# Two of the four causal mask pieces of a step go through ScalarE and GpSimd, and the program's steps are put in a new order

## What was changed

`MASKED`, the number of banks of a `mask` step that DVE takes, goes from three to two. ACT copies the other two banks, one after the other, each as its own instruction with its own signal. One GpSimd select then covers both, 1024 columns instead of 512. `ORDER` is a new list with the same computing steps; other banks are claimed, and the place of steps against each other changes nearly everywhere, in the two later blocks as well. At the start `q_high` and `q_bias` come ahead of `kv_high` and `kv_bias`. `KEEP_BUSY` has other places and 66 multiplications in sum instead of 74.

```diff
@@ -47,7 +47,8 @@
 PAIR = 2
 BLOCK = PAIR * HD
 PAIRS_A = HEADS // PAIR
-MASKED = PAIRS_A - 1
+MASKED = PAIRS_A - 2
+COPIED = PAIRS_A - MASKED
 GK_SLOTS, ATT_SLOTS = 2, 2
 
 
...
@@ -59,119 +60,118 @@
-    ("ids", 0, 0, 0), ("spread", 0, 0, 0, 0), ("ids", 1, 0, 0), ("spread", 1, 0, 0, 1), ("kv_high", 0, 0, 0),
-    ("hot", 0, 0, 0), ("look", 0, 0, 0, 2), ("hot", 1, 0, 0), ("look", 1, 0, 0, 3), ("embed", 0, 0, 0),
-    ("kv_bias", 0, 0, 0, 4), ("stats", 0, 0, 0), ("pow", 0, 0, 0), ("xn", 0, 0, 0), ("kv_low", 0, 0, 0),
-    ("q_high", 0, 0, 0), ("embed", 1, 0, 0), ("q_bias", 0, 0, 0, 5), ("turn", 0, 0, 0, 6), ("q_add", 0, 0, 0),
-    ("high", 0, 0, 0), ("low", 0, 0, 0), ("stats", 1, 0, 0), ("kv", 0, 0, 0, 7), ("pow", 1, 0, 0),
...
-    ("state", 1, 0, 0, 0), ("floor", 0, 0, 0), ("norm", 0, 0, 0), ("sum", 0, 0, 0, 4), ("mask", 1, 0, 0),
-    ("chain", 0, 0, 0), ("qk", 1, 0, 1, 6, 7, 1, 5), ("unit", 0, 0, 0, 3), ("state_low", 1, 0, 0),
-    ("unit_out", 0, 0, 0), ("wo", 0, 0, 0, 2), ("av", 1, 0, 0, 4), ("mask", 1, 0, 1), ("av", 1, 0, 1),
-    ("av", 1, 0, 2), ("av", 1, 0, 3), ("apply", 1, 0, 0), ("head_bias", 0, 0, 0, 5), ("norm", 1, 0, 0),
-    ("sum", 1, 0, 0, 3), ("wo_out", 0, 0, 0), ("stats", 0, 1, 0), ("pow", 0, 1, 0), ("floor", 1, 0, 0),
...
-    ("sum", 0, 1, 0, 3), ("q_out", 1, 1, 0), ("state", 1, 1, 0, 4), ("qk", 1, 1, 0, 6, 0, 5, 2), ("chain", 0, 1, 0),
-    ("mask", 1, 1, 0), ("w_low", 0, 2, 0), ("unit", 0, 1, 0, 1), ("qk", 1, 1, 1, 3, 7, 2, 6), ("unit_out", 0, 1, 0),
-    ("av", 1, 1, 0, 0), ("mask", 1, 1, 1), ("wo", 0, 1, 0, 5), ("wo_out", 0, 1, 0), ("av", 1, 1, 1), ("av", 1, 1, 2),
-    ("av", 1, 1, 3), ("state_low", 1, 1, 0), ("apply", 1, 1, 0), ("norm", 1, 1, 0), ("stats", 0, 3, 0),
-    ("pow", 0, 3, 0), ("sum", 1, 1, 0, 1), ("xn", 0, 3, 0), ("turn", 0, 3, 0, 6), ("high", 0, 3, 0),
...
+    ("ids", 0, 0, 0), ("spread", 0, 0, 0, 0), ("ids", 1, 0, 0), ("q_high", 0, 0, 0), ("hot", 0, 0, 0),
+    ("spread", 1, 0, 0, 1), ("look", 0, 0, 0, 2), ("hot", 1, 0, 0), ("look", 1, 0, 0, 3), ("q_bias", 0, 0, 0, 4),
+    ("embed", 0, 0, 0), ("stats", 0, 0, 0), ("pow", 0, 0, 0), ("embed", 1, 0, 0), ("kv_high", 0, 0, 0),
+    ("xn", 0, 0, 0), ("kv_low", 0, 0, 0), ("turn", 0, 0, 0, 5), ("stats", 1, 0, 0), ("kv_bias", 0, 0, 0, 6),
+    ("high", 0, 0, 0), ("low", 0, 0, 0), ("pow", 1, 0, 0), ("xn", 1, 0, 0), ("kv", 0, 0, 0, 7), ("q_add", 0, 0, 0),
...
+    ("mask", 1, 0, 0), ("chain", 0, 0, 0), ("state_low", 1, 0, 0), ("qk", 1, 0, 1, 5, 4, 2, 6),
+    ("biases_low", 0, 0, 0), ("floor", 1, 0, 0), ("unit", 0, 0, 0, 7), ("unit_out", 0, 0, 0), ("av", 1, 0, 0, 3),
+    ("mask", 1, 0, 1), ("wo", 0, 0, 0, 0), ("av", 1, 0, 1), ("av", 1, 0, 2), ("av", 1, 0, 3), ("apply", 1, 0, 0),
+    ("head_high", 0, 0, 0), ("head_bias", 0, 0, 0, 1), ("norm", 1, 0, 0), ("wo_out", 0, 0, 0), ("stats", 0, 1, 0),
+    ("pow", 0, 1, 0), ("xn", 0, 1, 0), ("sum", 1, 0, 0, 2), ("turn", 0, 1, 0, 7), ("chain", 1, 0, 0),
+    ("unit", 1, 0, 0, 6), ("high", 0, 1, 0), ("low", 0, 1, 0), ("f1", 0, 0, 0, 5), ("unit_out", 1, 0, 0),
...
+    ("q_out", 1, 1, 0), ("qk", 1, 1, 0, 7, 4, 0, 3), ("unit", 0, 1, 0, 2), ("mask", 1, 1, 0),
+    ("qk", 1, 1, 1, 1, 6, 7, 0), ("unit_out", 0, 1, 0), ("wo", 0, 1, 0, 4), ("av", 1, 1, 0, 3), ("av", 1, 1, 1),
+    ("mask", 1, 1, 1), ("state_low", 1, 1, 0), ("av", 1, 1, 2), ("av", 1, 1, 3), ("apply", 1, 1, 0),
+    ("norm", 1, 1, 0), ("wo_out", 0, 1, 0), ("stats", 0, 3, 0), ("pow", 0, 3, 0), ("sum", 1, 1, 0, 2),
+    ("xn", 0, 3, 0), ("turn", 0, 3, 0, 1), ("high", 0, 3, 0), ("low", 0, 3, 0), ("f1", 0, 1, 0, 7),
...
 ]
-KEEP_BUSY = {("spread", 0, 0, 0): 6, ("look", 0, 0, 0): 1, ("kv_bias", 0, 0, 0): 3, ("kv", 0, 0, 0): 4,
-             ("kv", 0, 0, 1): 2, ("qk", 1, 0, 1): 4, ("unit", 0, 0, 0): 4, ("wo", 0, 0, 0): 2, ("sum", 1, 0, 0): 2,
-             ("unit", 1, 0, 0): 5, ("f2", 1, 0, 0): 1, ("turn_v", 0, 1, 0): 4, ("state", 1, 1, 0): 3,
-             ("sum", 1, 1, 0): 6, ("f1", 0, 1, 0): 4, ("turn", 0, 4, 0): 13, ("head", 0, 0, 0): 4,
-             ("f1", 1, 1, 1): 6}
+KEEP_BUSY = {("spread", 0, 0, 0): 5, ("look", 0, 0, 0): 1, ("q_bias", 0, 0, 0): 1, ("turn", 0, 0, 0): 8,
+             ("kv_bias", 0, 0, 0): 4, ("kv", 0, 0, 0): 1, ("qk", 1, 0, 1): 3, ("unit", 0, 0, 0): 1,
+             ("turn", 0, 1, 0): 5, ("turn_v", 0, 1, 0): 1, ("kv", 1, 1, 0): 1, ("state", 1, 1, 0): 2,
+             ("unit", 0, 1, 0): 2, ("sum", 1, 1, 0): 4, ("f1", 0, 1, 0): 3, ("turn", 0, 4, 0): 14,
+             ("head", 0, 0, 0): 4, ("f1", 1, 1, 2): 3, ("f1", 1, 1, 3): 3}
...
@@ -456,7 +456,7 @@
         elif step == "qk":
             for g in range(PAIRS_A):
                 out.append(("bank", ("qk", s, l, j, g), *(
-                    (att_made[s], MASKED * (2 * l + j) + g + 1) if g < MASKED else (att_copied, mask_at[s, l, j]))))
+                    (att_made[s], MASKED * (2 * l + j) + g + 1) if g < MASKED else (att_copied, COPIED * (mask_at[s, l, j] - 1) + g - MASKED + 1))))
         elif step == "av" and j == 0:
             out.append(("bank", ("av", s, l), av_made[s], 2 * l + 2))
         elif step == "sum":
@@ -545,9 +545,9 @@
                 .then_inc(ln_rstd[s], 1)
         elif step == "mask":
 
-            pool.wait_ge(att_copied, mask_at[s, l, j])
+            pool.wait_ge(att_copied, COPIED * mask_at[s, l, j])
             scores_of_pair = att[uses.place["att", s, l, j]][:, :, PAIR * MASKED:, :]
-            pool.affine_select(scores_of_pair, scores_of_pair, [[0, 2], [0, PAIR], [1, P]], ALU.is_ge, 0.0,
+            pool.affine_select(scores_of_pair, scores_of_pair, [[0, 2], [0, PAIR * COPIED], [1, P]], ALU.is_ge, 0.0,
                                base=1 - P, channel_multiplier=1).then_inc(att_selected, 1)
 
     def vector_setup(dve):
@@ -856,10 +856,11 @@
                 for n in range(STREAMS):
                     act.wait_ge(x_step[n], 1)
             uses.wait_free(act, ("att", s, l, j))
-            act.wait_ge(p_qk[s], 2 * J * l + PAIRS_A * j + MASKED + 1)
-            act.activation(att[uses.place["att", s, l, j]][:, :, PAIR * MASKED:, :],
-                           bank("qk", s, l, j, MASKED)[:].rearrange("p (n r t) -> p n r t", n=2, r=PAIR), ACT.Copy)\
-                .then_inc(att_copied, 1)
+            for g in range(MASKED, PAIRS_A):
+                act.wait_ge(p_qk[s], 2 * J * l + PAIRS_A * j + g + 1)
+                act.activation(att[uses.place["att", s, l, j]][:, :, PAIR * g:PAIR * g + PAIR, :],
+                               bank("qk", s, l, j, g)[:].rearrange("p (n r t) -> p n r t", n=2, r=PAIR), ACT.Copy)\
+                    .then_inc(att_copied, 1)
 
         elif step == "vT_out":
```

More of the change, by code:

```diff
@@ L67 @@
[L67 to L76, removed]
@@ L82 @@
-    ("av", 1, 0, 2), ("av", 1, 0, 3), ("apply", 1, 0, 0), ("head_bias", 0, 0, 0, 5), ("norm", 1, 0, 0),
-    ("sum", 1, 0, 0, 3), ("wo_out", 0, 0, 0), ("stats", 0, 1, 0), ("pow", 0, 1, 0), ("floor", 1, 0, 0),
-    ("xn", 0, 1, 0), ("turn", 0, 1, 0, 6), ("high", 0, 1, 0), ("chain", 1, 0, 0), ("low", 0, 1, 0),
-    ("unit", 1, 0, 0, 7), ("unit_out", 1, 0, 0), ("f1", 0, 0, 0, 1), ("wo", 1, 0, 0, 2), ("gelu", 0, 0, 0),
-    ("wo_out", 1, 0, 0), ("f1", 0, 0, 1, 4), ("f1", 0, 0, 2, 0), ("gelu", 0, 0, 1), ("stats", 1, 1, 0),
@@ L87 @@
[L87 to L101, removed]
@@ L107 @@
-    ("av", 1, 1, 3), ("state_low", 1, 1, 0), ("apply", 1, 1, 0), ("norm", 1, 1, 0), ("stats", 0, 3, 0),
-    ("pow", 0, 3, 0), ("sum", 1, 1, 0, 1), ("xn", 0, 3, 0), ("turn", 0, 3, 0, 6), ("high", 0, 3, 0),
-    ("low", 0, 3, 0), ("f1", 0, 1, 0, 3), ("f1", 0, 1, 1, 7), ("f1", 0, 1, 2, 2), ("f1", 0, 1, 3, 5),
-    ("floor", 1, 1, 0), ("chain", 1, 1, 0), ("gelu", 0, 1, 0), ("gelu", 0, 1, 1), ("unit", 1, 1, 0, 0),
-    ("f2", 0, 1, 0, 4), ("unit_out", 1, 1, 0), ("wo", 1, 1, 0, 6), ("wo_out", 1, 1, 0), ("stats", 1, 3, 0),
@@ L112 @@
[L112 to L121, removed]
@@ L122 @@
-    ("w_int", 0, 0, 0), ("xn", 1, 4, 0), ("gram_low", 0, 1, 0), ("t1_even", 0, 0, 0), ("t1_odd", 0, 0, 1),
-    ("t1_even", 0, 0, 1), ("turn", 1, 4, 0, 7), ("keys", 0, 0, 0, 6), ("high", 1, 4, 0), ("keys_out", 0, 0, 0),
-    ("b_low", 0, 0, 0), ("keys", 0, 0, 1, 5), ("keys_out", 0, 0, 1), ("r", 0, 0, 0, 0, 4), ("r", 0, 0, 1, 1, 3),
-    ("w_low", 0, 3, 0), ("low", 1, 4, 0), ("r_high", 0, 0, 0), ("r_high", 0, 0, 1), ("head", 1, 0, 0, 7),
-    ("r_low", 0, 0, 0), ("head", 1, 0, 1, 6), ("head_out", 1, 0, 0), ("head_out", 1, 0, 1), ("t1", 0, 1, 0, 5, 0),
@@ L142 @@
-    ("b_low", 1, 0, 1), ("r_low", 1, 0, 0), ("r", 1, 1, 0, 1, 7), ("r", 1, 1, 1, 6, 2), ("b_turn", 0, 1, 0, 5),
-    ("r_low", 1, 0, 1), ("b_turn", 0, 1, 1, 0), ("m", 1, 0, 0, 4), ("b_high", 0, 1, 0), ("b_low", 0, 1, 0),
-    ("m", 1, 0, 1), ("b_high", 0, 1, 1), ("r_high", 1, 1, 0), ("b_low", 0, 1, 1), ("b_up", 0, 0, 0, 3),
-    ("r_high", 1, 1, 1), ("r_low", 1, 1, 0), ("r_low", 1, 1, 1), ("b_gate", 0, 0, 0, 5), ("b_gate", 0, 1, 0, 0),
-    ("silu", 0, 0, 0), ("silu", 0, 1, 0), ("m", 1, 1, 0, 1), ("b_gate", 0, 2, 0, 7), ("hid", 0, 0, 0),
@@ L147 @@
```

(75 more changed lines are left out.)

72 lines of the change are left out of this document (51 added, 21 removed).

## The computation

```python
def _scan_attn(x, ...):
    q, k, v = ...                                # (x @ W + b), 8 heads of 16
    k = _causal_fft_conv(sb, k)
    v = _causal_fft_conv(sb, v)
    Z = jnp.einsum('bhsd,bhse->bhsde', v, k)
    gl = Z.reshape(Bx, H, Sx, HD * HD) @ gk + gb
    gates = (jax.nn.relu(gl) ** 2 + EPS)[..., None]
    cum_gZ = jnp.cumsum(gates * Z, axis=2)       # causal: the sum over earlier tokens
    cum_g = jnp.cumsum(gates, axis=2)
    attn = cum_gZ / (cum_g + EPS)
    o = jnp.einsum('bhsd,bhsde->bhse', q, attn)
    o = o / jnp.maximum(jnp.linalg.norm(o, axis=3, keepdims=True), EPS)
    return o.transpose(0, 2, 1, 3).reshape(Bx, Sx, Dx) @ ok + ob

for i in range(L):                               # L = 2 layers, D = 128
    x = x + _scan_attn(_ln(x), ...)
    x = x + gelu(_ln(x) @ ff1_k[i] + ff1_b[i]) @ ff2_k[i] + ff2_b[i]
h = _ln(x) @ out_k + out_b                       # 256 wide
h = h + _L0_attn_ref(_layernorm(h), ...)         # einsum k,v -> kv; q @ kv; @ W_o.T
h = h + _L0_ffn_ref(_layernorm(h), ...)          # (silu(x @ wg.T) * (x @ wu.T)) @ wd.T
```

## Baseline

| what | value |
| --- | --- |
| median of 3 runs | 250.83 us |
| time of the profiled execution | 250.75 us |
| its span, slowest core | 248.9 us (the cores: 246.3 to 248.9) |
| PE busy | 236.3 us, 95% of the span |
| DVE, ACT, POOL busy | 149.0, 98.1, 45.7 us |
| multiplications of zeros (L1727) | 148 rows, 21.6 us busy, the last at 125.4 us |
| PE busy from 140 to 240 us | 100.0 of 100 us |
| granted PE clock | 0.999 of full speed on this core |

### Profiler output for the unedited kernel

The page is one execution under the profiler, slowest core; times in us unless marked ns, Lnnn a source line. Parts: engine busy times, 40 slices in busy tenths (PEclk is TensorE's granted clock), DMA queues, the critical chain, the costliest instruction groups (busy, mean ns, idle before and its releaser), DMA issues.

```text
span 248.9 us, 5592 instructions; the slowest of 8 cores (246.3 to 248.9 us)
## 1 busy us (share of the span) xinstructions
PE 236.3 (95%) x2260; PEld 209.4 (84%) x2260; DVE 149.0 (60%) x407; ACT 98.1 (39%) x190; POOL 45.7 (18%) x46
## 2 busy tenths in 40 slices
...
DMA packets 3706, 11.85 MB, mean 48 GB/s; under 512 B 353, under 2 KB 1761, under 8 KB 3042
## 3 DMA queue, kind: packets, MB, share of 16 engines
...
...
## 4 chain that ended last, share of the span: by engine, by line
PE 79%; DVE 12%; issue 3%; POOL 2%; ACT 2%; DVEq 0%; ACTq 0%; POOLq 0%
PE ps L1671 9%; PE ps L1565 8%; PE ps L1566 8%; PE ps L1567 8%; PE ps L1152 5%; PE ps L1686 4%; PE ps L1727 4%; PE ps L1616 3%; PE ps L1632 3%; PE ps L1015 3%; PE ps L897 3%; POOL rstd L544 2%; PE ps L1070 2%; PE ps L899 2%; PE ps L898 2%
## 5 line engine op out<-in xcount | busy, mean ns | idle before, releaser
L1727 PE MATMUL ps<-zeros 128*128 128x128 f32 x148 | 21.6, 293 | 1.3 <-DVE ones L555 1.3
L1727 PEld LDWEIGHTS ps<-zeros 128*128 128x128 f32 x148 | 19.6, 204 | 2.6 <-DVE ones L555 1.3
L544 POOL TENSOR_TENSOR rstd<-var,minus_half 128x4 f32<-128x4 f32 x10 | 10.1, 1012 | 61.6 <-DVE var L643 61.6
L1375 POOL TENSOR_TENSOR hids_low<-hid,hids_high 128x512 fp32r<-128x512 f32 x10 | 12.8, 1296 | 35.0 <-ACT hids_high L1554 35.0
L823 ACT ACTIVATE xn<-x,shift,rstd 128x128 f32<-128x128 f32 x20 | 8.7, 485 | 20.5 <-DVE shift L649 20.3
L1152 PE MATMUL ps<-w_f,wide 128*128 128x128 f32 x128 | 15.8, 275 | 0.0
L1152 PEld LDWEIGHTS ps<-w_f,wide 128*128 128x128 f32 x128 | 15.3, 192 | 0.4 <-issue 0.2
L1458 DVE TENSOR_TENSOR hid<-silu,ps 128x512 f32<-128x512 f32 (+1 forms) x13 | 8.1, 642 | 12.4 <-POOL hids_low L1375 5.4
L724 DVE TENSOR_TENSOR att<-ps,masks 128x512 f32<-128x512 f32 x24 | 15.0, 682 | 0.4 <-PE ps L1070 0.4
L1356 POOL TENSOR_TENSOR brstd<-bvar,minus_half 128x4 f32<-128x4 f32 x4 | 4.0, 1012 | 57.3 <-DVE bvar L1394 57.3
L892 ACT ACTIVATE wide<-ps,columns 128x512 f32<-128x512 f32 x16 | 10.9, 687 | 7.5 <-PE ps L899 7.5
...
## 6 DMA issues: line engine op xcount, KB each, us to landing
...
```

Source lines behind the costliest of these rows:

```text
L544: pool.tensor_tensor(rstd[s][:], var[s][:], minus_half[:], ALU.pow)\
L1375: pool.tensor_tensor(hids[1][:, halves, :], hid[:, half, :], hids[0][:, halves, :].bitcast(F32), ALU.subtract).then_inc(hid_low[s], 1)
L1727: pe.matmul(bank(*name)[:, 0:P], zeros[:], zeros[:], start=True, stop=True)
```

## Measured

The kernel now needs 2.4% more time.

| kernel | median | ratio to before, 95% interval | span of the profiled execution |
| --- | --- | --- | --- |
| before | 250.52 us (4 runs) | 1 | 248.9 us |
| changed | 256.62 us (4 runs, 256.41 to 257.2) | 1.0244 (1.0226 to 1.0263) | 255.3 us (its own time 257.2 us) |

The kernel became 6.1 us slower.

A forecast was written before the change was run, and what follows sets the result against it. Bound taken: before 140 us, the chain of waits through VectorE, ScalarE and GpSimd's layernorm power. Gains of 2.0 and 0.6 us, less 0.6 for the later select, net -2.0 us: 248.8 us, range 246.3 to 251.6.

The forecast's parts named there:

- the new order as a whole: Order of steps: can shorten little from 140 to 240 us; credited only with earlier query weights at the start, 0.6 us.
- the fewer zeros only follow the shorter gaps: TensorE's multiplications of zeros, 66 for 74: they follow the shorter gaps and are no gain of their own.
- VectorE's chain, said not to wait for the later select: GpSimd's doubled select makes scores ready 1.24 us later; mostly hidden by the other stream's products, with VectorE's chain not waiting.
- One multiplication fewer in each of three steps: 2.0 us.: Second stream's masks ahead of VectorE's residual additions (45.3, 98.5 us) and one at 97.3 us: gain about 3 x 0.68 us.
- At the start another 0.6 us.: Two query-weight parts, 0.29 us each, between normalised input and its transposed copy; taking them earlier gains 0.6 us.
- The later select: 0.6 us.: Second copy and doubled select (estimated 1.28 us) delay the scores by 1.24 us; half of one delay charged, 0.6 us.
- The strongest way to the other side: TensorE waits for the select in four layer and stream rounds, 4 x 1.24 = 5.0 us, against 2.6 gain: 253.2 us.

## Looking back

### Why the prediction was wrong

The prediction was 248.8 us (246.3 to 251.6), faster by 2.0; measured were 256.6 us, slower by 6.1.

**The main cause, which the prediction did not have.** The new order lets GpSimd run two subtractions of 1024 columns (2.35 and 2.52 us, for weights needed much later) at 85.3 us, just as VectorE turns to gating the keys in layer 2. While GpSimd runs them, VectorE's gating instructions, whose two inputs lie in SBUF, do not get through: the two took 5.00 us where they had taken 0.76. TensorE stood for 4.6 us, its granted clock fell to 0.50 (1.2 GHz), and the stretch behind it ran at that level up to about 95 us. With only these two subtractions moved to a later place, and everything else of the change kept, the gating took 0.76 us again and the kernel 251.0 us, ratio 1.001 (1.000 to 1.002). With the old masks in the new order the same move took the kernel from 261.1 to 254.5 us. The other way round, with one subtraction moved to that place in the kernel before, an instruction of 0.24 us took 1.28 us and the kernel 251.8, ratio 1.0045 (1.0028 to 1.0061). The loss splits in two. The sums of squares behind the product began at 98.28 us in the changed kernel, with the subtractions moved at 92.04, and with multiplications of zeros put into TensorE's gap, which kept its clock up, at 96.33. So of 6.24 us the late keys make 4.3 and the fallen clock 1.95.

The Trainium skill has the rule for it: page "SBUF — State Buffer", section "Who interferes with whom", lets GpSimd and VectorE share one pair of ports, as an exclusive lock. There a VectorE instruction with two SBUF inputs contends with a GpSimd instruction that reads SBUF; one with at most one SBUF input, and `tensor_reduce`, go free. The traces agree: the reduction kept 0.67 us beside a select and a subtraction, and the mask multiplications, which have one input in PSUM and one in SBUF, kept 0.68 us (longest 0.69) though one set ran from 98.5 us beside the subtraction of 97.2 to 99.5 us. That a port is what they share is the page's word; the runs show only that the one waits for the other.

**The step that failed: the new order as a whole, put at nothing.** The prediction looked in the order for what it takes off the chain, and not for what it sets beside each other; GpSimd's work off the chain counted as free. It is not, as shown above. In both orders the first subtraction stands behind the second mask step of the first stream; the second one, which had stood behind a mask step of the other stream, now follows the first at once. The new order also puts ScalarE's copies for that second mask step ahead of its copies of the other stream's convolution (82.0 us, where the second mask's copy had been at 86.9), so GpSimd was free for the subtractions at 85.3 and 87.6 us and not at 88.2 and 97.2: just when the gating began. And "the fewer zeros only follow the shorter gaps" did not hold at this place: a gap of 4.6 us opened that had no zeros in it.

**VectorE's chain, said not to wait for the later select.** It does wait. The select of 1024 columns held instructions of VectorE as the subtractions did: in the changed kernel one of 0.18 us took 1.02 us in the norm chain at 40.4 us, and ahead of the gating two of 0.24 and 0.19 us took 0.45 and 1.02 us.

**"One multiplication fewer in each of three steps: 2.0 us."** Too large, and never the split's alone. In layer 1 the residual addition came at 46.67 us for 47.12 before: 0.45 us, and not 0.68, since it now waited for TensorE's output product and no longer for VectorE. In layer 2 of the kernel with the subtractions moved, the gate's reduction began 0.99 us earlier than before (83.13 for 84.12), but with the instructions held by the selects the gating itself began no earlier (85.38 for 85.34). GpSimd's power for the next layernorm began at 102.15 us for 102.88, a lead of 0.73 in all. Nothing of it reached the end: the last VectorE instruction began at 243.95 us, before at 243.82, and the spans were 249.1 and 248.9. Of a lead of 0.67 us on TensorE at 134.5 us, 0.32 was left behind a new wait of 0.25 us for a low part of the Gram matrix; where the rest went is not shown.

**"At the start another 0.6 us."** Nothing. ScalarE's copy of the turned input came at 14.54 us for 14.97, but this lead was that of the normalisation ahead of it (13.13 for 13.56): between the two lay 1.41 us in both kernels. With the query weights gone from there, ScalarE stood for 0.53 us until TensorE had turned the input. Then VectorE put the second stream's statistics between the copy and the low part, which began at 15.82 for 15.67, and TensorE's first key product began at 16.66 for 16.50. What lead there was had been spent at once.

**"The later select: 0.6 us."** Mis-sized. The select was shorter than estimated (1.10 us for 1.28), its price larger: with the new masks in the old order the kernel took 253.4 us, ratio 1.0107 (1.0078 to 1.0136). In its trace TensorE waited 1.7 us for selects, and a VectorE instruction of 0.19 us was held for 0.98. In the new order, where TensorE waits only 0.2 us for selects, the split helps: 254.5 us with the old masks, 251.0 with the new, both with the subtractions moved. On four of the eight cores some 1.5 us of this difference are a fallen clock in the kernel with the old masks.

**"The strongest way to the other side: TensorE waits for the select in four rounds, 253.2 us."** The wrong mechanism for the change as made, in which TensorE waited 0.2 us for selects. That the new masks in the old order came to 253.4 us is near it by luck: TensorE waited 1.7 us for selects there, and not 5.0.
